# Re-ordering the feed-forward adds, the gate arithmetic and the fill-in work of a delta-rule attention stage

### Which function is being tuned?

```python
ffn = jax.nn.relu(x @ Wf1 + bf1) @ Wf2 + bf2
x = _layernorm(x + ffn, g3, be3)
...
q = silu(short_conv(hidden_states @ Wq, conv_q))     # k, v alike; short_conv has 4 taps
mix_inp = silu(short_conv(hidden_states @ Wmix, conv_mix))
q = silu(q); k = silu(k)
beta = sigmoid(hidden_states @ Wb); gamma = sigmoid(hidden_states @ Wdec)
# delta rule: q, k l2-normed; attn = inverse of (I + strictly lower part of k_beta k^T)
u = attn @ v
w = attn @ k_beta
o_i = q_i @ S + attn_i @ u_adj
# ema rule over v with gamma
mix = sigmoid(mix_inp + mix_bias)
o = (1 - mix) * o_d + mix * ema_out
out = rms_norm(o) @ Wo
x = x + ffn_of_experts(...)
```

### What was edited?

Six moves; the arithmetic is the same, except that the products of `nT_s[1]` go from VectorE to GpSimd.

1. The index XOR and the two adds of 128x2048 (`xa` + bf2, `xres` + be3) leave the loop of splits and stand in a row ahead of split 2.
2. The gates: beta and gamma are finished ahead of the mix convolution, and the whole mix chain (VectorE and ScalarE in turns) ahead of the first projection block.
3. Turning the gates on TensorE follows projection 2 and not 4; its copy on VectorE stands at block 4 and not 6.
4. The sum of the squares of k follows projection 8 and not 9; the Gram products of k (`gram_done`) stand behind projections 9 and 10, not behind the last one; ScalarE copies the first norm row in its round 10 and not 9.
5. `nT_s[1]` is made by GpSimd.
6. The values are turned two tiles at a time behind levels 1 and 2, not one tile in each level, and ScalarE scales them in the same pairs.

```diff
--- before.py
+++ after.py
@@ -1287,17 +1287,14 @@
             dve.wait_ge(sem("split_high"), 2 + 2 + c + 1)
             dve.tensor_tensor(xb_l[:, c, :], bank[c], xb_h[:, c, :].bitcast(F32), ALU.subtract)\
                .then_inc(sem("turned_copied"), 1)
+        dve_xor(dve, link)
+        dve.wait_ge(sem("rows_loaded"), 64 + 64)
+        dve.wait_ge(sem("normed"), 2 * NT + NT)
+        dve.wait_ge(sem("x_loaded"), 32)
+        link(dve.tensor_tensor(xa[:, :, :], xa[:, :, :], over_tiles(bf2[:, :]), ALU.add))
+        link(dve.tensor_tensor(xres[:, :, :], xres[:, :, :], over_tiles(rows3[:, 1, :]), ALU.add))
         for k in range(2, len(SPLITS) - 1):
             split(k)
-            if k == 4:
-                dve_xor(dve, link)
-            elif k == 7:
-                dve.wait_ge(sem("rows_loaded"), 64 + 64)
-                dve.wait_ge(sem("normed"), 2 * NT + NT)
-                link(dve.tensor_tensor(xa[:, :, :], xa[:, :, :], over_tiles(bf2[:, :]), ALU.add))
-            elif k == 10:
-                dve.wait_ge(sem("x_loaded"), 32)
-                link(dve.tensor_tensor(xres[:, :, :], xres[:, :, :], over_tiles(rows3[:, 1, :]), ALU.add))
         for n, t in STEPS:
             if n == 3:
                 dve.wait_ge(sem("ffn_done"), t + 1)
@@ -1542,10 +1539,11 @@
         link(pool.tensor_tensor(norms[:, 0, :], norms[:, 0, :], mhalf[:, 0:NM], ALU.pow))
         pool.tensor_tensor(scal[:, 0, :], norms[:, 0, :], norms[:, 0, :], ALU.mult).then_inc(sem("norms_ready"), 1)
 
-        pool.wait_ge(sem("level_ready"), 2)
-        for l in range(2, len(LEVELS)):
+        for l in range(1, len(LEVELS)):
             for h in (0, 1):
-                if l == 2:
+                if l == 1:
+                    pool.wait_ge(sem("nT_ready"), h + 1)
+                elif l == 2:
                     pool.wait_ge(sem("values_ready"), NC)
                 pool.tensor_tensor(eight(nT_s[l], h), eight(nT_all, h), each_own(l), ALU.mult).then_inc(sem("level_ready"), 1)
         pool.wait_ge(sem("norms_summed"), 2)
@@ -1562,10 +1560,13 @@
 
         dve.wait_ge(sem("delta_small_loaded"), 16 * 9)
         dve.tensor_scalar(hbias[:, :], mbias[:, :], 0.5, None, ALU.mult).then_inc(sem("hbias_ready"), 1)
+        for i, g in enumerate((beta, gamma)):
+            dve.wait_ge(sem("gate_tanh"), i + 1)
+            dve.tensor_scalar(g[:, :], g[:, :], 0.5, 0.5, ALU.mult, ALU.add).then_inc(sem("gates_ready"), 1)
+
         logit = bank[4][0:GH, :].rearrange("p (b s) -> p b s", b=B)
         mix3 = mixr[:, :].rearrange("p (b s) -> p b s", b=B)
         dve.wait_ge(sem("gates_done"), 1)
-        dve.wait_ge(sem("gate_tanh"), 2)
         link(dve.tensor_scalar(mix3, logit, cmix[:, TAPS - 1:TAPS], None, ALU.mult))
         for k in range(1, TAPS):
             ins = dve.scalar_tensor_tensor(mix3[:, :, k:S], logit[:, :, 0:S - k], cmix[:, TAPS - 1 - k:TAPS - k],
@@ -1573,8 +1574,11 @@
             if k < TAPS - 1:
                 link(ins)
         ins.then_inc(sem("mix_conv"), 1)
-        for g in (beta, gamma):
-            dve.tensor_scalar(g[:, :], g[:, :], 0.5, 0.5, ALU.mult, ALU.add).then_inc(sem("gates_ready"), 1)
+        dve.wait_ge(sem("mix_tanh"), 1)
+        dve.scalar_tensor_tensor(mixr[:, :], trow[:, :], 1.0, mixr[:, :], ALU.add, ALU.mult).then_inc(sem("mix_conv"), 1)
+        dve.wait_ge(sem("mix_tanh"), 2)
+        dve.tensor_scalar(mixr[:, :], trow[:, :], 0.5, 0.5, ALU.mult, ALU.add).then_inc(sem("gates_ready"), 1)
+
 
         def norms_out(i):
 
@@ -1591,7 +1595,7 @@
             ins.then_inc(sem("silu_first" if m < 2 * NC else "values_ready"), 1)
 
         for n in range(NPROJ):
-            if n == 6:
+            if n == 4:
                 dve.wait_ge(sem("gates_turned"), 1)
                 dve.tensor_copy(gtok[:, :, :, :].rearrange("p a t h -> p (a t h)"), bank[7][:, 0:2 * NM])\
                    .then_inc(sem("gtok_ready"), 1)
@@ -1608,14 +1612,8 @@
                     if k < TAPS - 1:
                         link(ins)
                 ins.then_inc(sem("conv_done"), 1)
-            if n == 0:
-                dve.wait_ge(sem("mix_tanh"), 1)
-                dve.scalar_tensor_tensor(mixr[:, :], trow[:, :], 1.0, mixr[:, :], ALU.add, ALU.mult).then_inc(sem("mix_conv"), 1)
             if 1 <= n <= 2 * NC:
                 first_gate(n - 1)
-            if n == 1:
-                dve.wait_ge(sem("mix_tanh"), 2)
-                dve.tensor_scalar(mixr[:, :], trow[:, :], 0.5, 0.5, ALU.mult, ALU.add).then_inc(sem("gates_ready"), 1)
         dve.wait_ge(sem("gtok_ready"), 1)
         dve.wait_ge(sem("norms_ready"), 1)
         bt = gtok[:, 0, :, :].rearrange("p t h -> p (t h)")
@@ -1641,8 +1639,6 @@
         norms_out(1)
         for h in (0, 1):
             dve.wait_ge(sem("nT_ready"), h + 1)
-            dve.tensor_tensor(eight(nT_s[1], h), eight(nT_all, h), each_own(1), ALU.mult).then_inc(sem("level_ready"), 1)
-        for h in (0, 1):
             link(dve.tensor_tensor(eight(xmT, h), eight(nT_all, h), each_own(0), ALU.mult))
             dve.tensor_tensor(eight(xmT, h), each_own(IDENT), eight(xmT, h), ALU.subtract).then_inc(sem("xmT_ready"), 1)
         for h in (0, 1):
@@ -1712,6 +1708,9 @@
             act.activation(g[:, :], bank[4][32 * (i + 1):32 * (i + 1) + GH, :], ACT.Tanh, scale=0.5).then_inc(sem("gate_tanh"), 1)
         act.wait_ge(sem("mix_conv"), 1)
         act.activation(trow[:, :], mixr[:, :], ACT.Tanh, scale=0.5).then_inc(sem("mix_tanh"), 1)
+        act.wait_ge(sem("mix_conv"), 2)
+        act.wait_ge(sem("hbias_ready"), 1)
+        act.activation(trow[:, :], mixr[:, :], ACT.Tanh, scale=0.25, bias=hbias[:, :]).then_inc(sem("mix_tanh"), 1)
 
         def src(n):
             return feats[n // NC][:, n % NC, :]
@@ -1722,10 +1721,6 @@
                 act.wait_ge(sem("proj_done"), n + 1)
                 act.activation(src(n), bank[n % 4], ACT.Copy, scale=conv[:, n // NC, n % NC, TAPS - 1:TAPS])\
                    .then_inc(sem("first_tap"), 1)
-            if n == 1:
-                act.wait_ge(sem("mix_conv"), 2)
-                act.wait_ge(sem("hbias_ready"), 1)
-                act.activation(trow[:, :], mixr[:, :], ACT.Tanh, scale=0.25, bias=hbias[:, :]).then_inc(sem("mix_tanh"), 1)
             if 1 <= n <= NPROJ:
                 act.wait_ge(sem("conv_done"), n)
                 act.activation(th[:, n - 1, :], src(n - 1), ACT.Tanh, scale=0.5).then_inc(sem("tanh_first"), 1)
@@ -1736,8 +1731,8 @@
                 i, m = (n - 4) // NC, (n - 4) % NC
                 act.wait_ge(sem("feature_ready"), n - 3)
                 act.activation(squares[i][:, m, :], (kf, qf)[i][:, m, :], ACT.Square).then_inc(sem("squares_ready"), 1)
-            if n in (9, 12):
-                act.wait_ge(sem("norms_done"), 1 if n == 9 else 3)
+            if n in (10, 12):
+                act.wait_ge(sem("norms_done"), n - 9)
                 act.copy(norm_rows[n // 12], bank[6]).then_inc(sem("rows_copied"), 1)
         for h in (0, 1):
             act.wait_ge(sem("transposed_n"), h + 1)
@@ -1754,7 +1749,9 @@
             for h in (0, 1):
                 act.wait_ge(sem("y_done"), 2 * (l - 1) + h + 1)
                 act.copy(eight(ylev, h), eight_bank(h)).then_inc(sem("y_ready"), 1)
-            scaled_values(l - 1)
+            if l in (1, 2):
+                scaled_values(2 * l - 2)
+                scaled_values(2 * l - 1)
         for t in range(NT):
             act.wait_ge(sem("c_done"), t + 1)
             act.copy(four(ybuf, t), bank[4 + t]).then_inc(sem("c_ready"), 1)
@@ -1823,15 +1820,18 @@
                 for j, (w, x) in enumerate(((dw_h[i], xT_h), (dw_h[i], xT_l), (dw_l[i], xT_h))):
                     k = pe.matmul(bank[n % 4], w[:, c, cols], x[:, c, :], start=c == 0 and j == 0, stop=c == NC - 1 and j == 2)
             k.then_inc(sem("proj_done"), 1)
-            if n == 4:
+            if n == 2:
                 pe.wait_ge(sem("gates_ready"), 3)
                 for i, g in enumerate((beta, mixr)):
                     for t in range(NT):
                         k = pe.transpose(bank[7][:, (i * NT + t) * GH:(i * NT + t + 1) * GH], g[:, t * P:(t + 1) * P],
                                          ident[0:GH, 0:GH])
                 k.then_inc(sem("gates_turned"), 1)
-            if n == 9:
+            if n == 8:
                 sum_squares(0)
+            if n in (9, 10):
+                pe.wait_ge(sem("feature_ready"), NC)
+                products(n - 5, n - 9, kf, kf, "gram_done")
             if n == 10:
                 turn_norms(0)
 
@@ -1857,9 +1857,6 @@
                 k = pe.transpose(bank[b0][:, level_matrix(m)], src(m), ident[:, :])
             k.then_inc(sem(done), 1)
 
-        pe.wait_ge(sem("feature_ready"), NC)
-        for h in (0, 1):
-            products(4 + h, h, kf, kf, "gram_done")
         sum_squares(1)
         turn_norms(1)
         pe.wait_ge(sem("feature_ready"), 2 * NC)
@@ -1870,13 +1867,6 @@
```

(17 more changed lines are left out.)

### What does the profiler show before the change?

The page is one execution under the profiler, slowest core; times in us unless marked ns, Lnnn a source line. Parts: engine busy times, 40 slices in busy tenths (PEclk is TensorE's granted clock), DMA queues, the critical chain, the costliest instruction groups (busy, mean ns, idle before and its releaser), DMA issues.

```text
span 1432.4 us, 32262 instructions
## 1 busy us (share of the span) xinstructions
PE 1380.6 (96%) x13488; PEld 1070.5 (75%) x13488; DVE 829.9 (58%) x1397; ACT 674.0 (47%) x1436; POOL 466.3 (33%) x340
## 2 busy tenths in 40 slices
PE   8799999999999999999999998998899999999998
PEld 7688888888888888888888876886796744444444
DVE  6773455555655565566556557567875444444445
ACT  3435465565565656645656454544533233333332
POOL 5585344534452445344525203413542000000000
PEclk9889999999999999999999999999999899999999
DMA  7101001110111011101110027004310288888881
GB/s 279 50 16 45 27 24 45 50 35 12 50 45 35 17 46 50 45 2 49 46 47 4 1 103 279 0 1 177 147 33 0 70 346 350 350 352 352 351 345 40
DMA packets 36711, 154.65 MB, mean 108 GB/s; under 512 B 5076, under 2 KB 5076, under 8 KB 24152
## 3 DMA queue, kind: packets, MB, share of 16 engines
q1 hardware_dynamic: 36568, 152.59, 27.8%
HBM read 151.52 MB, written 1.06 MB: 107 GB/s over the span
## 4 chain that ended last, share of the span: by engine, by line
PE 85%; DVE 9%; ACT 3%; issue 2%; DMA 1%; POOL 0%; SPq 0%; ACTq 0%; DVEq 0%
PE ring L760 34%; PE ring L2217 8%; PE turnbank L867 7%; PE pv L2272 6%; PE pv L2217 4%; PE sc L849 4%; PE sc L1357 3%; PE pv L885 3%; PE ring L1369 2%; PE sc L2288 1%; DVE nm L1041 1%; PE sc L426 1%; ACT prob L946 1%; DMA w_in<-in_wk 1%; PE sc L1843 1%
## 5 line engine op out<-in xcount | busy, mean ns | idle before, releaser
L703 POOL TENSOR_TENSOR x_l<-x_f,x_h 128x768 fp32r<-128x768 f32 (+1 forms) x112 | 213.9, 1928 | 384.1 <-ACT x_h L685 383.0
L760 PE MATMUL ring<-wb_h,x_h 128*128 128x256 f32 (+1 forms) x736 | 218.4, 297 | 2.1 <-ACT v L834 1.9
L760 PE MATMUL ring<-wb_h,x_l 128*128 128x256 f32 (+1 forms) x736 | 206.3, 280 | 0.0
L760 PE MATMUL ring<-wb_l,x_h 128*128 128x256 f32 (+1 forms) x736 | 206.1, 280 | 0.0
L1041 DVE TENSOR_REDUCE nm<-sc 128x2 f32<-128x898 f32 (+1 forms) x128 | 129.4, 1021 | 84.0 <-PE sc L849 83.8
L760 PE MATMUL ring<-x_h,wb_h 128*128 128x384 f32 (+1 forms) x448 | 164.7, 368 | 1.0 <-ACT kT L834 1.0
L946 ACT ACTIVATE prob<-sc,nm 128x384 f32<-128x384 f32 (+1 forms) x256 | 156.1, 618 | 17.5 <-DVE nm L1046 11.0
L760 PEld LDWEIGHTS ring<-wb_h,x_h 128*128 128x128 f32 (+1 forms) x736 | 135.4, 184 | 28.6 <-issue 13.8
L760 PE MATMUL ring<-x_h,wb_l 128*128 128x384 f32 (+1 forms) x448 | 155.3, 347 | 0.0
L760 PE MATMUL ring<-x_l,wb_h 128*128 128x384 f32 (+1 forms) x448 | 155.2, 346 | 0.0
L867 PE MATMUL turnbank<-ident,prob 128*128 128x128 f32 x864 | 133.4, 277 | 8.4 <-ACT prob L946 5.1
(11 more groups left out here) (524 smaller groups left out, 2730.0 us busy)
## 6 DMA issues: line engine op xcount, KB each, us to landing
w_raw<-in_ew SPq DMA_DIRECT2D x96, 1024.0 KB, 10.2
x_f<-in_ctx SPq DMA_DIRECT2D x48, 384.0 KB, 5.1
x_f<-in_ctx SPq DMA_DIRECT2D x16, 452.0 KB, 3.7
wf1b<-in_wf SPq DMA_DIRECT2D x1, 2560.0 KB, 17.3
wf2b<-in_wf SPq DMA_DIRECT2D x1, 2560.0 KB, 23.4
wf1a<-in_wf SPq DMA_DIRECT2D x1, 1536.0 KB, 7.9
wf2a<-in_wf SPq DMA_DIRECT2D x1, 1536.0 KB, 11.5
xin<-in_x SPq DMA_DIRECT2D x1, 1024.0 KB, 5.7
```

The costliest lines, as they stand in the source:

```text
L703: pool.tensor_tensor(x_l[s % 2][i][:, :, 0:w], x_f[s % 2][i][:, :, 0:w], x_h[i][:, :, 0:w].bitcast(F32), ALU.subtract)\
L760: m = pe.matmul(out, stationary(u, c), moving(w, c), start=opens and c == 0 and n == 0, stop=c == 1 and n == 2, skip_group_check=True)
```

### How long did it take before?

| | before |
|---|---|
| median of 3 runs | 1430.78 us (1429.37 to 1433.69) |
| profiled execution, its time | 1433.69 us |
| profiled execution, its span | 1432.4 us |
| PE, PEld busy | 1380.6 us (96%), 1070.5 us (75%) |
| DVE, ACT, POOL busy | 829.9 us (58%), 674.0 us (47%), 466.3 us (33%) |
| mean granted TensorE clock | 0.981 |

### What happened to the run time?

Slower: a run takes 0.53% more time than it did.

The kernel after takes 1439.76 us in the median of 4 runs (1438.75 to 1440.85), beside 1431.11 us before (median of 4); the ratio is 1.0053 (95% interval 1.0037 to 1.0068). All 23 runs of after from this occasion lie between 1435.05 and 1443.11 us, with 1439.01 as their median. Measured again on another occasion, with 4 runs of its own beside 13 runs of before, it takes 1440.01 us and the ratio is 1.0072 (1.0055 to 1.0089). By these ratios it is 7.6 to 10.3 us slower, where I had forecast 1433.0 us, plus 2.0.

A forecast was written before the change was run, and what follows sets the result against it. It took the feed-forward net as bound by TensorE and the projections by VectorE. Terms 0.2 + 2.5 - 1.6 + 0.9 gave plus 2.0 us, so 1433.0 us, range 1429.3 to 1437.0.

The forecast's parts named there:

- the mix chain: Ahead of the first projection: bouncing between VectorE and ScalarE costs 1.6 us, 0.9 comes back from gate operations, net plus 0.7 us.
- a product given to GpSimd: Level 1: two 0.69 us products leave VectorE ahead of the awaited update; GpSimd's, near 1.3 us each, are in time; minus 1.6 us.
- values turned in pairs: Levels 2 and 3: paired values hold ScalarE two times 1.14 us, so the copy of y comes late; plus 0.9 us.
- the hole in which VectorE waits for the first hidden block: Feed-forward start: VectorE's 4.55 us wait takes XOR and adds; first low half at 884.9 us, wanted at 884.75; plus 0.2 us.
- the move of squares, Gram products and norm row: End of projections: TensorE waits some 2.2 us for the last square, norm row a round later; last convolution about 1.8 us later.
- The tail that they leave: Behind the last projection: the Gram products that leave were not waited for there, so no gain was counted.

### Why was the prediction wrong?

The change makes the kernel 7.6 us slower by one measurement (ratio 1.0053, interval 1.0037 to 1.0068) and 10.3 us by another (1.0072, 1.0055 to 1.0089). I had predicted 2.0 us more, 1433.0 us (unrounded 1430.78 + 2.0 = 1432.8) with a range up to 1437.0, and had given "slower by over 0.3%" a chance of 0.23. The direction was right, the size was wrong: two of its costs were set far too low, and a gain that it counted was not there.

**The main cause** is two moves of nearly the same size, each of which makes TensorE wait for an engine that used to be ahead of it. At the start of the feed-forward net it waits 1.6 to 2.3 us for VectorE's first low half, and at the end of the projections 2.1 to 2.2 us for the last square of k, which ScalarE makes. With the XOR and the two adds put in front of the splits of the feed-forward net, and nothing else changed, the kernel takes 1.0029 of before (4.1 us more, interval 2.4 to 5.7). With the squares, Gram products and norm row moved among the last projections, and nothing else changed, it takes 1.0030 (4.3 us more, 2.1 to 6.3). With both taken out of the kernel after it takes 1.0002 (0.9991 to 1.0012) of before. Two changes of about 4 us that add up to the whole leave nothing of note to the other four together. For those four I had plus 0.7 (the mix chain), minus 1.6 (a product given to GpSimd) and plus 0.9 us (values turned in pairs), so 0.0 in all. That this sum agrees is luck: the traces have about plus 0.1, about none and plus 0.4, as told below. What the prediction lacked lies in the two moves, where it had 0.2 and 1.8 us.

**The feed-forward net: predicted 0.2 us, measured 4.1 by the times (2.4 to 5.7) and 1.9 to 3.6 by the traces.** I had the XOR and both adds fit into the hole in which VectorE waits for the first hidden block. I computed rightly when VectorE would have the first low half: 8.5 us behind the first hidden matmul by my sum, and 8.46 or 8.47 in all five profiles with the move. The step that failed was to set this against 8.37 us, the time at which TensorE wanted it in the one profile I had. In that execution the granted clock was 0.50 of full speed, the 1.2 GHz level, in the stretch of 876 to 882 us, where this stage starts; thirteen of its 24 hidden matmuls ran at that pace. Where the clock rose earlier, TensorE was ready at 6.56 and 6.70 us in the two profiles without the move: a kernel without the move gains what the clock gives, and one with it waits for VectorE, whatever the clock. The whole feed-forward net takes 88.73 and 88.88 us there, 90.76 to 90.77 with the move. In two of the five profiles with the move, the wait of 1.91 and 1.97 us was followed by matmuls 0.43 us apart again (granted clock 0.72 over six microseconds, where before had 0.96), and the net took 92.34 and 92.35 us. So the move costs 1.9 us by the traces, 3.6 where the clock falls behind the wait, and my 0.2 only beside an execution whose clock rises as late as in the one that was profiled (90.77 and 90.55 us). The Trainium skill, "TensorE: Matmul & The Clock Gate", Part 1, says that the number of slow matmuls at the start of a kernel varies from run to run of one kernel. The traces show the like in mid-kernel: at this stage 3 and 4 of the first hidden matmuls ran wholly at the 1.2 GHz level in the two profiles of after, and from 1 to 13 over all eight profiles.

**The projections: predicted 2.5 us, measured 4.** Of the 2.5 us, 1.8 were for the move of squares, Gram products and norm row, and 0.7 for the mix chain. The mechanism of the first was right: TensorE waits 2.2 us for the last square of k ahead of projection 9, and the norm row comes a round later, with projection 11 behind it. But the norms are turned 3.9 to 4.0 us later with this move, whether put into the kernel before (38.02 us behind the first projection beside 34.09) or left in the kernel after (38.17 beside 34.20). In the kernel before, the chain that ends last runs through VectorE's convolutions and gates until 1015.8 us, as I had it; in after it runs through TensorE from the sum of squares on (1012.30 us). Putting only the copy of the norm row back in its old round gave 1.3 of these (36.89 us); the other 2.7 are the wait for the square and the Gram products of 1.08 us, which push projection 10 behind. The step that failed is the size of the line that forms. I had charged the Gram products nothing, having asked only whether they were waited for at the place they leave; at their new place each stands in TensorE's stream ahead of what comes next, and the end of projection 10 went from 1015.5 to 1020.3 us, of which 1.1 us came from the feed-forward net. The tail that they leave gained nothing, as I had it: from VectorE's last convolution to the next transposes it is 5.53 us in before and after alike. VectorE's last convolution, which had waited 3.33 us, waited 4.98, and the one before it, which had not waited, 1.75. The clock comes on top: VectorE's last convolution starts 4.7 us behind the turning of the norms where projection 11 ran at 2.4 GHz and 6.3 where the clock fell in it. It had fallen in the profiled execution of before, but not in two other kernels with the old order, so the 40.35 us from the first projection to the last convolution that I took for the kernel's were 1.6 us of clock too long. The 0.7 us for the mix chain were too many: with it in place and the other two moves out, the norms are turned at 34.21 us, where it is 34.09 without it, and the kernel is as fast as before.

**Level 1 of the inverse: predicted minus 1.6 us, measured between minus 0.2 and plus 0.5.** I had reckoned that GpSimd would make the two masked products in 1.3 us each while VectorE went on at once. Timelines of after, GpSimd, VectorE and TensorE:

```profile
1037.13 3.45 POOL L1548 TENSOR_TENSOR nT_s<-nT_all,own 128x512 f32<-128x512 f32 x2 [9.90 <-ACT nT_all L1739]
...
1037.08 0.69 DVE L1642 TENSOR_TENSOR xmT<-nT_all,own 128x512 f32<-128x512 f32 x1 [1.50 <-ACT nT_all L1739]
1037.81 1.64 DVE L1643 TENSOR_TENSOR xmT<-own,xmT 128x512 f32<-128x512 f32 x1
1039.37 1.75 DVE L1642 TENSOR_TENSOR xmT<-nT_all,own 128x512 f32<-128x512 f32 x1
1041.16 0.69 DVE L1643 TENSOR_TENSOR xmT<-own,xmT 128x512 f32<-128x512 f32 x1
1041.77 0.68 DVE L1646 TENSOR_TENSOR qk<-turnbank,incl_own 128x512 f32<-128x512 f32 x1
...
1040.72 1.15 PE L1843 MATMUL sc<-xm,nT_s 64*64 64x64 f32 x32 [0.51 <-POOL nT_s L1548]
1042.55 1.15 PE L1843 MATMUL ring<-ylev,xmT 64*64 64x64 f32 x32 [0.69 <-DVE xmT L1643]
```

From the transposes to the first update it is 8.11 to 8.12 us in all five profiles with GpSimd's products and 7.62 to 8.32 in the three without: no gain. The step that failed is the overlap of the two engines. GpSimd took 3.45 us for its two products and not 2.6, and VectorE's took 1.64 and 1.75 us beside them; the one that began just ahead of GpSimd's took 0.69, as did the one behind their end. The 1.38 us of work that left VectorE came back as 2.0 us of longer instructions, and TensorE has a new wait for GpSimd, 0.51 us. The update itself waits for the next instruction in VectorE's stream, the masking of the products of q and k: it ended 0.1 us ahead of the update in all eight profiles, while the profile's arrow names the one before it, as it did in before. The trace shows the overlap, not its reason. The Trainium skill, "SBUF — State Buffer", "Who interferes with whom", says that a VectorE instruction with two SBUF inputs contends with a GpSimd instruction that reads SBUF; both are of that kind here, and the durations agree.

**Values turned in pairs: predicted plus 0.9 us, measured plus 0.3 to 0.4.** ScalarE is held as I said, but TensorE's wait for the copy of y is short:

```profile
1047.17 2.17 ACT L1745 ACTIVATE vtok<-sc,scal 128x128 f32<-128x128 f32 x8 [4.68 <-PE sc L1857]
...
1049.96 1.15 PE L1843 MATMUL ring<-ylev,xmT 64*64 64x64 f32 x32 [0.38 <-ACT ylev L1751]
```

From level 1's update to the first copy of the products of the values it is 25.09 to 25.18 us with the pairs and 24.76 to 24.78 without.

**What stays open.** The first move costs 4.1 us by the times, with 2.4 as the lower end of the interval, and 1.9 to 3.6 by the traces; with the clock falling behind its wait in two of five profiles the traces come to 2.6 us on average (an estimate: 1.9 and two fifths of the 1.6 that a fall adds), near the lower end of the interval, and what lies above that has no place in the traces yet. The traces have the stage of the projections between 42.70 and 46.06 us in the three profiles with the whole second move, and where the clock falls differs from one to the next; how often it falls at which wait was not measured. Each profile is one execution. The two measurements of after, 1.0053 and 1.0072, agree within their intervals, and I can't say which is nearer.

### What carries over to other kernels?

Slack ahead of TensorE that one profile shows can be left by the clock of that execution: where its matmuls ran at the lower level, compute the slack again at the upper one before filling it with work of another engine (8.37 us became 6.56 here). Work put into a stream in program order, such as a square to be waited for or a row copied behind a late first tap, should be placed by when its input is there in every round, since a wait in one stream puts all that follows in it in line behind. Work that nobody waits for where it stands is not free where it goes: the Gram products cost nothing at the tail, and 1.08 us each between two projections. An elementwise product given to GpSimd was not free here, where VectorE was at a like one at that moment.

### What did the runs show of the hardware?

The length of TensorE's wait did not decide whether the clock fell behind it. Ahead of the first down product, waits of 1.91 and 1.97 us were followed by the 1.2 GHz level, and waits of 1.58, 1.80 and 2.28 us were not. Ahead of turning the norms, waits of 1.86 and 1.81 us (the kernel before, and before with the adds first) were followed by a fall in the next projection, waits of 1.92 and 1.93 us (two kernels with the old order of squares and Gram products) were not; of three waits of 1.21 us at that place, two were followed by a fall. Ahead of the sum of the squares, one of four waits of 2.1 to 2.2 us was. So such a wait cost its length alone or 1.6 us more. And two instructions of VectorE, 0.69 us each in the kernel before, took 1.64 and 1.75 us beside GpSimd's.
